# Dispatch to top-1 experts in eight groups, with a fixed region of rows for each expert

### What does this kernel compute?

```python
h = h + ffn(_layernorm(h, axis=-1))
# ffn, for the 8000 normalized rows xf:
logits = xf @ Wg + bg
scores = jax.nn.softmax(logits, axis=-1)
top_s, top_i = jax.lax.top_k(scores, 1)
idx = top_i[:, 0]
sc = top_s[:, 0]
out = jnp.zeros_like(xf)
for e in range(n_experts):
    h = jax.nn.relu(xf @ W1[e] + b1[e]) @ W2[e] + b2[e]
    out = jnp.where((idx == e)[:, None], h, out)
out = out * sc[:, None]
```

### What does the change do?

Every expert gets a region of its own in `slot_rows`, 8,256 rows long, so the start of each expert's rows is fixed. Routing goes in eight groups of eight batches; a running count of each expert carries over from group to group, and GpSimd stores the eight batches of a group after computing rstd for the group after next. ScalarE normalizes, straight into `rows`. The clearing of all of `slot_rows` (10,320 KB) is replaced by one empty tile and, once the counts are known, one cleared tile behind the last row of each expert. A table `tile_row`, made at the end, gives the first row of each of the 40 tiles, and the loads of `stage_top1` read it.

```diff
+REGION = N + TILE
+EMPTY_TILE = E * REGION
+SPARE = EMPTY_TILE + TILE
...
+    WB = 2 * GB
+    NW = B // WB
...
-            sp.dma_start(T.slot_rows[0:NTILES * TILE, :].rearrange("(i n) c -> n i c", n=128),
-                         over(empty[:], NTILES * TILE // 128)).then_inc(emptied, 16)
+            sp.dma_start(T.slot_rows[EMPTY_TILE:EMPTY_TILE + TILE, :].rearrange("(i n) c -> n i c", n=128),
+                         over(empty[:], TILE // 128)).then_inc(emptied, 16)
...
+            sp.wait_ge(ends_done, 1)
+            for e in range(E):
+                row = sp.value_load(end_row[0:1, e:e + 1], min_val=e * REGION, max_val=e * REGION + N)
+                sp.dma_start(T.slot_rows[bass.ds(row, TILE), :].rearrange("(i n) c -> n i c", n=128),
+                             over(empty[:], TILE // 128)).then_inc(emptied, 16)
...
+            def rstd_of(w):
+                pool.wait_ge(mv_done, WB * (w + 1))
+                if w >= 1:
+                    pool.wait_ge(z_done, w)
+                pool.tensor_tensor(var_eps[:], mv[:, :, 1], eps[:], ALU.add).then_inc(eps_added, 1)
+                pool.tensor_scalar(neg_mean[:], mv[:, :, 0], -1.0, None, ALU.mult).then_inc(negated, 1)
+                pool.wait_ge(eps_added, w + 1)
+                pool.tensor_tensor(rstd[:], var_eps[:], neg_half[:], ALU.pow).then_inc(rstd_done, 1)
+                pool.wait_ge(rstd_done, w + 1)
+                pool.wait_ge(negated, w + 1)
+                pool.tensor_tensor(shift_by[:], neg_mean[:], rstd[:], ALU.mult).then_inc(shift_done, 1)
+
+            def dispatch(w):
+                pool.wait_ge(h_copied, w + 1)
+                pool.wait_ge(score_done, w + 1)
+                pool.wait_ge(slot_done, w + 1)
...
+                for b in range(w * WB, (w + 1) * WB):
+                    pool.indirect_dma_start(out=T.slot_rows,
+                                            out_offset=bass.IndirectOffsetOnAxis(ap=slot[:, b:b + 1], axis=0),
+                                            in_=rows[:, b, :], in_offset=None).then_inc(dispatched, 16)
+
+            rstd_of(0)
...
+            rstd_of(1)
+            for w in range(NW):
+                if w + 2 < NW:
+                    rstd_of(w + 2)
+                dispatch(w)
             pool.wait_ge(dispatched, 16 * B)
...
+            def places(w):
...
+                pe.matmul(p_place[:], earlier[:], hot[:], start=True, stop=False, skip_group_check=True)
+                for b in range(WB - 1):
+                    last = pe.matmul(p_place[:, b + 1:WB, :], all_ones[:], over(hot[:, b, :], WB - 1 - b),
+                                     start=False, stop=(b == WB - 2), skip_group_check=True)
...
+                pe.matmul(p_count[:], all_ones[:], hot_sum[:], start=(w == 0), stop=True,
+                          skip_group_check=True).then_inc(counts_made, 1)
...
+            for w in range(NW):
+                if w + 1 < NW:
+                    transposes(w + 1, (w + 1) % 2)
+                places(w)
+                if w + 1 < NW:
+                    route(w + 1, (w + 1) % 2)
...
+            def normalize(w):
+                act.wait_ge(shift_done, w + 1)
+                for b in range(WB):
+                    last = act.activation(rows[0:L, w * WB + b, 0:D], T.H[:, w * WB + b, :], ACT.Identity,
+                                          bias=shift_by[:, b:b + 1], scale=rstd[:, b:b + 1])
...
+            normalize(0)
+            keep_zT(0, 0)
+            copy_h(0)
+            for w in range(NW):
+                if w + 1 < NW:
+                    normalize(w + 1)
+                exponentials(w)
+                if w + 1 < NW:
+                    keep_zT(w + 1, (w + 1) % 2)
+                    copy_h(w + 1)
...
+            def put(w, p):
...
+                dve.tensor_tensor(place[:], p_place[:], over(start[p][:], WB), ALU.add).then_inc(placed, 1)
+                dve.wait_ge(placed, w + 1)
+                dve.tensor_tensor(place[:], place[:], hot[:], ALU.mult).then_inc(own_place, 1)
+                dve.wait_ge(own_place, w + 1)
+                dve.tensor_reduce(slot_f[:], place[:], AX_X, ALU.add).then_inc(slot_summed, 1)
+                dve.wait_ge(slot_summed, w + 1)
+                dve.tensor_copy(slot[0:L, w * WB:(w + 1) * WB], slot_f[:]).then_inc(slot_done, 1)
...
+            moments(0)
+            moments(1)
...
+            for w in range(NW):
+                choose(w, w % 2)
+                if w + 2 < NW:
+                    moments(w + 2)
+                score(w)
+                put(w, w % 2)
...
 def stage_top1(T):
...
             def load(w, a):
                 i = 4 * w + a
-                sp.dma_start(rows[a][:], T.slot_rows[bass.ds(i * TILE, TILE), :].rearrange("(s n) c -> n s c", n=128)
+                row = sp.value_load(T.tile_row[0:1, bass.ds(i, 1)], min_val=0, max_val=EMPTY_TILE)
+                sp.dma_start(rows[a][:], T.slot_rows[bass.ds(row, TILE), :].rearrange("(s n) c -> n s c", n=128)
                              ).then_inc(rows_in[a], 16)
```

More of the change, by code:

```diff
@@ L2311, in stage_dispatch @@
         empty = sb("di_empty", [128, ROW])
[L2312 to L2317, removed]
-        rows = sb("di_rows", [128, B, ROW])
-        best = sb("di_best", [L, B])
@@ L2320, in stage_dispatch @@
[L2320 to L2338, removed]
-        slot = sb("di_slot", [128, B], I32)
+        stats = sb("di_stats", [L, WB, 6])
+        mv = sb("di_mv", [L, WB, 2])
+        var_eps = sb("di_var_eps", [L, WB])
@@ new lines, in stage_dispatch @@
+        neg_mean = sb("di_neg_mean", [L, WB])
+        neg_half = sb("di_neg_half", [L, WB])
+        eps = sb("di_eps", [L, WB])
+        rstd = sb("di_rstd", [L, WB])
+        shift_by = sb("di_shift_by", [L, WB])
+        zT = [sb(f"di_zT{p}", [D, 2, GB * L]) for p in range(2)]
+        rows = sb("di_rows", [128, B, ROW])
+        best = sb("di_best", [L, WB])
+        less = sb("di_less", [L, WB, E])
+        preference = sb("di_preference", [L, WB, E])
+        preference_int = sb("di_preference_int", [L, WB, E], I32)
@@ new lines, in stage_dispatch @@
+        first = sb("di_first", [L, WB])
+        hot = sb("di_hot", [L, WB, E], BF16)
+        hot_sum = sb("di_hot_sum", [L, E], BF16)
+        score_sum = sb("di_score_sum", [L, WB])
+        region_int = sb("di_region_int", [L, E], I32)
+        start = [sb(f"di_start{p}", [L, E]) for p in range(3)]
+        place = sb("di_place", [L, WB, E])
+        slot_f = sb("di_slot_f", [L, WB])
+        slot = sb("di_slot", [128, B], I32)
+        end_row = sb("di_end_row", [1, E], I32)
+        tiles_int = sb("di_tiles_int", [1, E], I32)
@@ L2340, in stage_dispatch @@
+        tiles_shifted = sb("di_tiles_shifted", [1, E], I32)
+        tiles = sb("di_tiles", [1, E])
+        ones_e = sb("di_ones_e", [1, E])
+        tile_end = sb("di_tile_end", [1, E])
+        gap = sb("di_gap", [1, E])
         tile_no = sb("di_tile_no", [1, NTILES])
@@ L2342, in stage_dispatch @@
         passed = sb("di_passed", [1, NTILES, E])
+        gaps = sb("di_gaps", [1, NTILES, E])
         tile_expert_f = sb("di_tile_expert_f", [1, NTILES])
[L2344 to L2347, removed]
+        gap_sum = sb("di_gap_sum", [1, NTILES])
+        tile_row_f = sb("di_tile_row_f", [1, NTILES])
+        p_zT = [ps(f"di_p_zT{p}", [D, 2, 512]) for p in range(2)]
+        p_logits = [ps(f"di_p_logits{p}", [L, 2, WB, E]) for p in range(2)]
+        p_place = ps("di_p_place", [L, WB, E])
+        p_count = ps("di_p_count", [L, E])
         weights_in = sem("di_weights_in")
@@ L2357, in stage_dispatch @@
         eps_added = sem("di_eps_added")
+        negated = sem("di_negated")
         rstd_done = sem("di_rstd_done")
+        shift_done = sem("di_shift_done")
         z_done = sem("di_z_done")
-        z_copied = sem("di_z_copied")
         h_copied = sem("di_h_copied")
@@ L2364, in stage_dispatch @@
         logits_made = sem("di_logits_made")
-        step = sem("di_step")
+        ones_set = sem("di_ones_set")
+        best_done = sem("di_best_done")
         less_done = sem("di_less_done")
         exp_done = sem("di_exp_done")
+        candidates_done = sem("di_candidates_done")
+        ranked = sem("di_ranked")
+        first_done = sem("di_first_done")
         hot_done = sem("di_hot_done")
+        hot_summed = sem("di_hot_summed")
         counts_made = sem("di_counts_made")
+        started = sem("di_started")
+        placed = sem("di_placed")
+        own_place = sem("di_own_place")
+        slot_summed = sem("di_slot_summed")
+        score_summed = sem("di_score_summed")
         score_done = sem("di_score_done")
         slot_done = sem("di_slot_done")
-        tile_expert_done = sem("di_tile_expert_done")
+        table = sem("di_table")
+        ends_done = sem("di_ends_done")
         dispatched = sem("di_dispatched")
@@ L2439, in _ @@
             pe.wait_ge(weights_in, 32)
[L2441 to L2453, removed]
-                last.then_inc(logits_made, 1)
```

(234 more changed lines are left out.)

31 lines of the change are left out of this document (14 added, 17 removed).

### What did one profiled run look like?

The page is one execution under the profiler, slowest core; times in us unless marked ns, Lnnn a source line. Parts: engine busy times, 40 slices in busy tenths (PEclk is TensorE's granted clock), DMA queues, the critical chain, the costliest instruction groups (busy, mean ns, idle before and its releaser), DMA issues. The chain is left out here.

```text
span 1684.9 us, 29391 instructions
## 1 busy us (share of the span) xinstructions
PE 1144.2 (68%) x8325; PEld 750.0 (45%) x8325; DVE 876.6 (52%) x2281; ACT 539.8 (32%) x1310; POOL 916.0 (54%) x831
## 2 busy tenths in 40 slices
PE   5369999999641113857705899999997570068885
PEld 5336666665211112535501455555554460057775
DVE  5746666665767892211114676667664470023432
ACT  2236666666210022212102333333321240034442
POOL 4943334441220176777766998888872226724443
PEclk9779999999865556888856899999998655589998
DMA  2120000000440102333352344434444472223321
GB/s 68 36 103 2 1 0 0 0 0 1 103 105 0 6 0 70 66 65 51 49 80 47 58 83 79 84 60 81 79 85 74 121 264 91 105 74 85 82 82 31
DMA packets 167561, 104.12 MB, mean 62 GB/s; under 512 B 99337, under 2 KB 160021, under 8 KB 166356
## 3 DMA queue, kind: packets, MB, share of 16 engines
q1 hardware_dynamic: 148773, 81.87, 21.4%
q0 software_dynamic: 16896, 21.23, 5.9%
q10 hardware_dynamic: 1839, 0.36, 0.1%
HBM read 53.95 MB, written 50.41 MB: 62 GB/s over the span
## 5 line engine op out<-in xcount | busy, mean ns | idle before, releaser
L1828 POOL TENSOR_TENSOR oa_prod_pool<-oa_q,oa_k 128x1680 f32<-128x1680 f32 (+7 forms) x128 | 297.5, 2368 | 53.3 <-ACT oa_q L2064 41.0
L665 ACT ACTIVATE at_probs<-at_p_s,at_neg_top 125x125 f32<-125x125 f32 x512 | 145.8, 373 | 116.0 <-DVE at_neg_top L739 116.0
L2660 POOL DMA_INDIRECT out_dram<-tp_result,tp_token x80 | 82.4, 1030 | 119.5 <-DVE tp_result L2753 107.3
L739 DVE TENSOR_REDUCE at_neg_top<-at_p_s 125x4 f32<-125x500 f32 x128 | 86.7, 678 | 114.3 <-PE at_p_s L541 112.5
L541 PE MATMUL at_p_s<-at_k_heads,at_q 128*125 128x500 f32 x256 | 133.3, 602 | 3.3 <-POOL at_k_heads L474 3.3
L2171 DVE TENSOR_TENSOR oa_prod_dve<-oa_p_q,oa_k 128x1728 f32<-128x1728 f32 (+1 forms) x64 | 127.8, 2002 | 8.2 <-ACT oa_k L2071 8.2
L1438 POOL DMA_INDIRECT h_rows<-ec_y,ec_rows_out x64 | 103.0, 1610 | 24.3 <-issue 22.9
L1931 PE MATMUL oa_p_zk<-oa_dense,oa_v_ones 125*32 125x125 f32 x1024 | 91.8, 529 | 34.9 <-DMA oa_dense<-diagonals 33.2
L2721 ACT ACTIVATE tp_hidden<-tp_p_hidden,tp_now 128x256 f32<-128x256 f32 x160 | 70.9, 475 | 99.2 <-PE tp_p_hidden L2685 99.2
L550 PEld LDWEIGHTS at_p_st<-ident,at_probs 125*125 125x125 f32 x512 | 75.6, 188 | 59.0 <-issue 58.3
L1127 POOL TENSOR_TENSOR ch_numbers<-ch_hot_lo,ch_seq_no 125x2048 bf16<-125x2048 bf16 x8 | 42.5, 5318 | 105.5 <-DVE ch_hot_lo L1322 105.5
(11 more groups left out here) (344 smaller groups left out, 2659.4 us busy)
## 6 DMA issues: line engine op xcount, KB each, us to landing
slot_rows<-di_empty SPq DMA_DIRECT2D x1, 10320.0 KB, 41.6
tp_rows<-slot_rows SPq DMA_DIRECT2D x40, 258.0 KB, 2.7
diagonals<-oa_probs SPq DMA_DIRECT2D x16, 515.6 KB
oa_dense<-diagonals SPq DMA_DIRECT2D x16, 500.0 KB
oa_dense<-diagonals SPq DMA_DIRECT2D x16, 372.0 KB
experts<-in_m_pack_dram SPq DMA_DIRECT2D x1, 4112.0 KB, 47.5
ec_w<-in_e_w_dram SPq DMA_DIRECT2D x16, 256.0 KB, 3.1
diagonals<-at_zeros SPq DMA_DIRECT2D x2, 1953.1 KB
```

What stands on the lines that cost most here:

```text
L665: last = act.activation(probs[half][:, j, :], p_s[half][0:L, j * L:(j + 1) * L], ACT.Exp, bias=neg_top[:, b, h:h + 1], scale=-1.0)
L739: dve.tensor_reduce(neg_top[:, b, half * HALF:(half + 1) * HALF], p_s[half][0:L, 0:HALF * L].rearrange("n (h m) -> n h m", h=HALF), AX_X, ...
L1828: last = pool.tensor_tensor(prod_pool[SLOT[u]][:, a:e, :, lo:L], query_window(q_sb[p], e - a, lo), key_window(p, e - a, first, lo), ALU.mult)
L2660: pool.indirect_dma_start(out=T.out_rows, out_offset=bass.IndirectOffsetOnAxis(ap=token[a][:, s:s + 1], axis=0), in_=result[a][:, s, :], i ...
```

### How fast was the old version?

| what | value |
|---|---|
| time, median of 3 runs | 1686.43 us (1685.32 to 1687.22) |
| the profiled execution's own time | 1686.7 us |
| its span in the trace | 1684.9 us |
| PE busy over the span | 1144.2 us (68%) |
| VectorE (DVE) busy | 876.6 us (52%) |
| ScalarE (ACT) busy | 539.8 us (32%) |
| GpSimd (POOL) busy | 916.0 us (54%) |

### What did the forecast say?

The prediction took GpSimd's sequence as the bound: routing, then 64 indirect stores, then the experts' stage. Its terms, 44.5 - 12.5 - 4 - 2, give about 26 us won, so 1661 us, range 1647 to 1677 us.

### What happened to the run time?

The edit saved 1.6% of the run time.

The changed kernel takes 1659.78 us as the median of 4 runs (1657.11 to 1661.72), beside 1686.11 us of the kernel before (4 runs, 1685.32 to 1687.22). The ratio is 0.9842, with a 95% interval of 0.9825 to 0.9859: 26.3 us, or 1.6%, are gone.

What follows compares the result with a forecast made beforehand.

Steps and rivals of the forecast that it cites:

- The first store comes 44.5 us earlier: Start of the routing and dispatch stage: first store 21.5 us after the stage's start instead of 66 us, 44.5 us won.
- Five computations of rstd between the stores cost 12.5 us: GpSimd, between the 64 dispatch stores: five further computations of rstd at 2.5 us each, 12.5 us lost.
- Stores beside a busy VectorE take longer, 4 us in all: The 64 dispatch stores: each takes 1.030 us against 0.964 us beside a busy VectorE, 4 us lost.
- Stores as slow as the expert scatter, 1.61 us each, and a time near 1697 us: Dispatch stores among running routing: 0.65 us more each, 41 us in all, kernel near 1697 us; chance of slower 0.09.
- Reading a tile's row before the first load costs 2 us: Start of the experts' stage: reading a tile's first row before the first load costs perhaps 2 us.
- The clearing of 10 MB was hidden behind the routing, so that its removal brings nothing by itself: Dispatch stage: clearing of 10 MB goes away but was done behind the routing, so no gain was counted for it.

### Why the prediction came true, and where it missed

**The main cause.** The kernel became faster because the stores no longer wait for the whole routing: with the stores held back until every token is routed, and all else as changed, the kernel takes 1697.87 us instead of 1659.78 us, which is also 11.8 us slower than the kernel before. The overlap brings 38.1 us, the other parts of the change cost 11.8 us, and the measured 26.3 us are what is left.

**The first store comes 44.5 us earlier: held.** It was estimated to move from 66 to 21.5 us after the stage's start, from the durations of the old kernel's operations. It stands at 21.25 us: 14.3 us to the first choice, 5 us for choice, places and the moments of the third group, and the rest for the end of that group's rstd on GpSimd and the issue. That the sum came out so near is in part luck. The estimate gave 13 us to the first logits and 8.5 us from there to the store; counted from the start of the logits' matmul, as the old kernel's 9 us were, the first part is 10.7 us and the second 10.5 us. The third group's rstd is needless for the first store; it stands ahead of it only by program order.

**Five computations of rstd between the stores cost 12.5 us: held.** A store follows the last by 1.26 us within a group and by 3.88 us across such a computation, 2.62 us more, 13.1 us for five. The term was 2.5 us for each. That GpSimd and not the routing sets the pace here was shown by giving it more to do: with two idle powers added at each of the five places, the stores stretched by 14.5 us and the kernel by 12.7 us. The routing is ready earlier: where no store goes out beside it, one group's choice follows the one before by 7.4 to 9.0 us, and GpSimd needs 12.85 us for a group.

**Stores beside a busy VectorE take longer, 4 us in all: wrong.** This term was mis-sized. It was taken from the output stores of the last stage, whose mean in the old kernel is 1.030 us against 0.964 us of the dispatch stores. That mean misled: the median of those 80 stores is 0.985 us, and seven of them, at 1.36 to 1.41 us, pull it up. In the changed kernel a store within a group takes 0.96 us and 1.26 us from start to start, as when GpSimd was alone; the mean of 0.972 us comes from the very first store (1.11 us, as in the old kernel) and from the store behind each of the five computations of rstd, which takes 1.08 to 1.09 us. The cost is 64 times 8 ns, half a microsecond and not 4 us. The Trainium skill ("SBUF — State Buffer", "SBUF: two separate sides") describes how a VectorE operation in a two-port mode can lock GpSimd out while it writes descriptors. VectorE was busy 15.14 us of the 37 us from 1373 to 1410 us, and the stores there keep their 0.96 us, but for the first of each group, so no such lock shows in this trace. Whether any of VectorE's operations there ran in such a mode the trace does not tell, so this does not test it.

**Stores as slow as the expert scatter, 1.61 us each, and a time near 1697 us: did not happen.** Their mean is 0.972 us. Running beside the routing did not make a store slow; what makes the scatter's stores slow was not tried.

**Reading a tile's row before the first load costs 2 us: near, but partly for another reason.** The 2 us came from no row. From the last store to the first load, 2.5 us were added. Reading the row and forming the address take 1.17 us of it (1456.33 to 1457.50 us). Another 0.62 us is the clearing of the dispatch stage's semaphores, 36 instead of 25, which took 2.06 us instead of 1.44 us ahead of it; the prediction hadn't seen that a stage with more semaphores starts the next one later. The other 0.7 us lies before the clearing, and its cause is open; in the five traces of the changed kernel and its variants the whole way from the last store to the first load varies by nearly as much, from 11.48 to 12.10 us.

**The clearing of 10 MB was hidden behind the routing, so that its removal brings nothing by itself: held, for its traffic.** With a write of the same size put back, into a tensor that nobody reads, the kernel takes 1659.61 us. But only the traffic is free. The old kernel's stores waited until the clearing had landed, which it did 19 us ahead of the first store. With the changed routing and no store beside it, the same write was issued 5.6 us after the stage's start and landed 46.1 us later, while the changed kernel's first store goes out 21.25 us after that start. Had the clearing of `slot_rows` itself been kept, with its wait, the first store would have come some 30 us later: an estimate from these figures, which no run tested. So the removal counts as a condition of the early start, though it saves no time of its own.

The sum of the prediction was 44.5 - 12.5 - 4 - 2 = 26 us, and 26.3 us were measured, although the term of the slower stores was too large by 3.5 us: that the two figures agree so closely is luck. The two traces, counted from the start of the stage, give 44.7 - 13.5 - 2.5 - 0.9 = 27.8 us: 0.6 us more for rstd, 0.5 us more before the first load and 0.9 us after it took back part of that error. The cause of those 0.9 us, from the first load to the end, is open. The traced executions differ by another 2.7 us ahead of the stage, in code that wasn't changed, about as much as the runs of one kernel differ among themselves (1657.11 to 1661.72 us).

### What carries over to other kernels?

Where one engine issues a long row of stores, look for what its first store waits for, and split the work ahead of it so that only a part is needed: the gain is the wait of the first store, less what the split makes dearer. The split routing here is itself slower, 74.4 against 66.0 us, and behind the first group that costs nothing, because a group of it takes 7.4 to 9.0 us and the stores of a group, with a computation of rstd, 12.85 us. An operation on the storing engine between two stores counted nearly in full here: of two powers that took 3.23 us, 2.82 us came on top. So price it there. And look for what the early stores must still wait for: here a clearing of the target, free while it ended ahead of the routing, would by the estimate above have held them up by some 30 us.

### What did the runs show of the hardware?

The stores' issue was not disturbed by a large write beside them, but the write was. With 10 MB of zeros written beside the stores, that write landed after 60.5 us instead of the 46.1 us that it took where no store ran in that time, and the experts' weights behind it after 65.3 us instead of 49.8 us; the stores took 93.47 us from first to last, against 93.48 us without the write. What a store's row shows is the issue: it lasts 0.96 us, while the dispatch stores of the kernel before had a median of 2.5 us from issue to landing. The Trainium skill says as much ("Perfetto Trace Analysis", "DMA Instruction — SWDGE (GPSIMD)"): the profiled end is that of writing descriptors, not of the data's movement. The trace agrees; the old kernel's DMA issues have:

```profile
slot_rows<-di_rows,di_slot POOLq DMA_INDIRECT x64, 2.5
```

A power on GpSimd grows with its columns: 1.02 us for 4 columns and 1.67 us for 8 in the stage's first computations, while an addition took 0.20 us for either.
